# A GNN layer on eight cores: bias rows spread one by one behind the first keys, three dummy products after the first transposes, and new orders on four engines

## The chip, the cores and the metric

The kernel runs on the 8 cores of one Trainium2 chip. Every core gets 8 of the 64 graphs and all of the weights; nothing is exchanged between cores. The metric is the device time in microseconds of the slowest core. The profile is of one execution, and unless it says otherwise it shows the slowest core of that execution, core 5.

## The reference, cut to what matters

```python
nx = layernorm(x) * g1 + b1                     # x: 64 graphs, 128 nodes, 256 columns
q, k, v = nx @ Wq + bq, nx @ Wk + bk, nx @ Wv + bv   # 8 heads of 32
scores = where(adj, q @ k.T / sqrt(32), -1e9)
x = x + (softmax(scores) @ v) @ Wo + bo
nx = layernorm(x) * g2 + b2
out = x + gelu(nx @ W1 + b1) @ W2 + b2          # 256 -> 1024 -> 256
```

## The kernel before

A core works on its 8 graphs in 4 pairs (index i; a graph is g). The program is written out by hand: each engine has its own list of calls, run in that order, and semaphores tie the lists together. Nothing is reordered by a scheduler, so a call that waits holds back all that is written behind it on its engine.

Products are made from split operands: an fp32 matrix is kept as an upper part (`_hi`, rounded) and a lower part (`_lo`, the rest), and three products (hi by hi, lo by hi, hi by lo) are summed. For one pair the steps are:

- `pair_stats`, `variances` (VectorE, DVE), `inv_std` (GpSimd, POOL), `pair_norm` (DVE) give the normalised `nx`.
- `transposed` (TensorE, PE) turns it; `transposed_out` (ScalarE, ACT) scales it into `nt_sb`; `upper_half` (DVE) and `lower_half` (POOL) split it. The first pair has pieces of its own: `first_upper`, `first_transposed_out` (ACT), `first_halves`, `first_lower` (DVE).
- `project_upper` and `project_lower` (PE) make keys and queries, `values` the values. `project_lower` needs the lower half of `nt`, `project_upper` doesn't. `keys_out`, `queries_out` (ACT), `first_query_out`, `values_out` (DVE) take them out of the banks.
- `scores` (PE), `scores_out` (DVE), `exps` (ACT), `reciprocals` (DVE), `normalise` (POOL), `weights_transposed` (PE), two `weights_out` (ACT the first half, DVE the second), `weighted_values` (PE), `heads_out` (ACT), `out_projection` (PE), `residual` (DVE).
- The MLP: `stats_2`, `norm_2`, `transposed_2`, `n2_out`, `split_2`, `up`, `up_out`, `gelu`, `split_h`, `down`, `outputs`, and the output DMAs of SyncE.

The weights are split too: `weights_hi` (ACT), `weights_lo` (DVE or POOL), `mlp_upper` (DVE), `mlp_lower` (POOL). The three bias rows `bv`, `bo` and `b2` come as single rows and are spread over 128 partitions by products with a column of ones (`spread_biases`) and copied out by `bias_rows_out`; `values_out`, `add_out_bias` and `add_mlp_bias` read them. `warm_up(n)` issues n dummy products of the identity with itself; no result of them is read. `WARM = (10, 1, 2)` says how many stand ahead of the wait for `x`, behind it, and behind the spreads.

## Time and profile before

| | |
|---|---|
| three runs | 106.81, 106.80, 106.47 us; median 106.8 us |
| the profiled execution: its time | 106.55 us |
| its span on the slowest core | 104.8 us (1.75 us of the time lie around it) |
| spans of the eight cores | 103.5 to 104.8 us |
| TensorE busy on core 5 | 99.2 us, 95% of the span |
| VectorE, ScalarE, GpSimd busy | 76.3 us (73%), 74.7 us (71%), 53.4 us (51%) |
| chain that ended last | TensorE 75%, GpSimd 10%, ScalarE 4%, DMA 3% |

The span is from the first to the last instruction of a core. All 8 cores run the same program, so a row of one core can be held against the same row of another. A product of fp32 operands is two instructions in the profile, a product of split operands is one. Products overlap, so the time that one costs the queue is the distance from its start to the start of the next group, and not its duration.

### The profile page before, as it was taken

How to read it: one execution, taken by the hardware profiler on the slowest of the kernel's cores; microseconds unless marked ns; L12 is line 12 of the kernel's file. 1: busy time of each engine (PE TensorE's matmuls, PEld its weight loads, DVE VectorE, ACT ScalarE, POOL GpSimd, SP SyncE). 2: the span in 40 equal slices, each digit the busy share in tenths (PEclk: the TensorE clock that was granted, in tenths of full speed). 3: DMA queues.
4: the chain of work that ended last, by engine and by line, in shares of the span. 5: the costliest groups of instructions: out<-in, count | busy, mean ns of one | idle time of the engine just before them, and what ended most of it. 6: DMA issues, size and time to landing. Idle time of an engine off the chain costs nothing.

```text
span 104.8 us, 2790 instructions; the slowest of 8 cores (103.5 to 104.8 us)
## 1 busy us (share of the span) xinstructions
PE 99.2 (95%) x942; PEld 93.7 (89%) x942; DVE 76.3 (73%) x287; ACT 74.7 (71%) x243; POOL 53.4 (51%) x66
## 2 busy tenths in 40 slices
PE   4989999799999999999999999999999999999990
PEld 4947989798988999899899997999999999999990
DVE  0378469989999989999899897998455865302551
ACT  3337449999999997994599935919899859307900
POOL 3125369969969999939784969396200000000000
PEclk9995799999999999999999999999999999999999
DMA  2699998000000000000000000000000202000023
GB/s 56 203 236 270 287 321 283 11 3 0 0 6 0 0 6 3 0 0 9 0 3 0 0 0 6 0 6 0 3 0 0 100 22 85 0 0 0 0 87 119
DMA packets 5060, 5.57 MB, mean 53 GB/s; under 512 B 563, under 2 KB 4790, under 8 KB 5046
## 3 DMA queue, kind: packets, MB, share of 16 engines
q1 hardware_dynamic: 4630, 5.00, 15.8%
q10 hardware_dynamic: 416, 0.39, 1.1%
q8 instruction: 8, 0.13, 0.5%
q14 instruction: 6, 0.05, 0.2%
HBM read 4.34 MB, written 1.05 MB: 51 GB/s over the span
## 4 chain that ended last, share of the span: by engine, by line
PE 75%; POOL 10%; ACT 4%; DMA 3%; DVE 2%; issue 2%; POOLq 0%; DVEq 0%
PE bank L1070 22%; PE bank L1051 22%; PE bank L1009 7%; PE bank L986 6%; PE bank L916 4%; POOL pw L315 3%; PE bank L880 3%; DMA xs<-in_x 3%; POOL nt_lo L298 2%; PE bank L972 2%; POOL rstd L290 2%; PE bank L999 2%; PE bank L1023 2%; ACT nt_sb L425 2%; PE bank L922 2%
## 5 line engine op out<-in xcount | busy, mean ns | idle before, releaser
L456 ACT ACTIVATE pw<-pw,min_z 128x128 f32<-128x128 f32 x64 | 24.9, 398 | 2.7 <-DVE min_z L650 2.7
L721 DVE TENSOR_TENSOR h_lo<-h_sb,h_hi 128x256 fp32r<-128x256 f32 x32 | 15.1, 479 | 12.9 <-ACT h_sb L493 12.9
L315 POOL TENSOR_TENSOR pw<-pw,rinv 128x512 f32<-128x512 f32 x16 | 16.7, 1049 | 4.3 <-DVE rinv L658 4.0
L1070 PE MATMUL bank<-mlp_hi,h_hi 128*128 128x256 f32 x64 | 18.4, 288 | 0.2 <-ACT n_sb L475 0.2
L1051 PE MATMUL bank<-n_hi,mlp_hi 128*128 128x256 f32 x64 | 18.6, 291 | 0.0
L1051 PE MATMUL bank<-n_lo,mlp_hi 128*128 128x256 f32 x64 | 18.1, 283 | 0.0
L1070 PE MATMUL bank<-mlp_lo,h_hi 128*128 128x256 f32 x64 | 18.1, 283 | 0.0
L1051 PE MATMUL bank<-n_hi,mlp_lo 128*128 128x256 f32 x64 | 18.1, 283 | 0.0
L1070 PE MATMUL bank<-mlp_hi,h_lo 128*128 128x256 f32 x64 | 18.1, 283 | 0.0
L650 DVE CUSTOM_DVE_ANT_0 pw<-bank,mask_add 128x128 f32<-128x128 f32 x64 | 14.4, 282 | 0.0
L1070 PEld LDWEIGHTS bank<-mlp_hi,h_hi 128*128 128x128 f32 x64 | 12.3, 192 | 0.5 <-DVE h_lo L721 0.4
L456 ACT ACTIVATION_READ_ACCUMULATOR pw<-pw,min_z 128x1 f32 x64 | 12.6, 196 | 0.0
L1051 PEld LDWEIGHTS bank<-n_hi,mlp_hi 128*128 128x128 f32 x64 | 12.3, 192 | 0.1
L1070 PEld LDWEIGHTS bank<-mlp_lo,h_hi 128*128 128x128 f32 x64 | 12.3, 192 | 0.0
L1051 PEld LDWEIGHTS bank<-n_hi,mlp_lo 128*128 128x128 f32 x64 | 12.3, 192 | 0.0
L1070 PEld LDWEIGHTS bank<-mlp_hi,h_lo 128*128 128x128 f32 x64 | 12.3, 192 | 0.0
L1051 PEld LDWEIGHTS bank<-n_lo,mlp_hi 128*128 128x128 f32 x64 | 12.3, 192 | 0.0
L329 POOL TENSOR_TENSOR mlp_lo<-mlp_raw,mlp_hi 128x512 fp32r<-128x512 f32 x8 | 10.7, 1348 | 2.7 <-DVE mlp_hi L680 2.7
L489 ACT ACTIVATE h_hi<-bank,cols 128x256 fp32r<-128x256 f32 x16 | 7.7, 483 | 5.0 <-PE bank L1051 4.9
L986 PE MATMUL bank<-ident,pw 128*128 128x128 f32 x64 | 9.8, 276 | 0.8 <-POOL pw L315 0.6
L916 PE MATMUL bank<-nt_hi,wqkv_hi 128*128 128x256 f32 x32 | 9.5, 318 | 0.0
L493 ACT ACTIVATE h_sb<-bank,cols 128x256 f32<-128x256 f32 x16 | 7.8, 485 | 1.7 <-DVE h_lo L721 1.7
(88 smaller groups left out, 238.4 us busy)
## 6 DMA issues: line engine op xcount, KB each, us to landing
mlp_raw<-in_w SPq DMA_DIRECT2D x2, 1024.0 KB, 10.3
xs<-in_x SPq DMA_DIRECT2D x3, 256.0 KB, 6.6
out<-xs SPq DMA_DIRECT2D x3, 256.0 KB, 2.2
qkv_raw<-in_wk ACTq DMA_DIRECT2D x1, 256.0 KB, 3.7
qkv_raw<-in_wq SPq DMA_DIRECT2D x1, 256.0 KB, 5.2
qkv_raw<-in_wv SPq DMA_DIRECT2D x1, 256.0 KB, 5.3
wo_sb<-in_wo SPq DMA_DIRECT2D x1, 256.0 KB, 7.3
out<-xs SPq DMA_DIRECT2D x2, 128.0 KB, 1.7
```

The source lines that it names most:

```text
L315: nc.gpsimd.tensor_tensor(pw[:, u, hs, :], pw[:, u, hs, :], rinv[:, u, hs].unsqueeze(2).to_broadcast([P, HPT, S]), ALU.mult).then_inc(p_do ...
L329: nc.gpsimd.tensor_tensor(mlp_lo[:, n, part], mlp_raw[:, n, part], mlp_hi[:, n, part].bitcast(FP32), ALU.subtract)\
L456: nc.scalar.activation(pw[:, u, h, :], pw[:, u, h, :], ACT.Exp, bias=min_z[:, u, h:h + 1], scale=-1.0, accum_out=sums[:, u, h:h + 1]).then ...
L489: nc.scalar.activation(h_hi[:, n % HB, :], sums_of, ACT.Gelu, bias=b1_cols[:, f:f + 1]).then_inc(h_hi_done, 1)
L493: nc.scalar.activation(h_sb[:, n % 2, :], sums_of, ACT.Gelu, bias=b1_cols[:, f:f + 1]).then_inc(gelu_done, 1)
L650: nc.vector.tensor_tensor_reduce(out=pw[:, u, h, :], in0=s_ps[j][:, g % 2, k, :], in1=mask_add[:, g, :], scale=-SCALE, scalar=3e38, op0=AL ...
L721: nc.vector.tensor_tensor(h_lo[:, n % HB, :], h_sb[:, n % 2, :], h_hi[:, n % HB, :].bitcast(FP32), ALU.subtract).then_inc(h_lo_done, 1)
L916: nc.tensor.matmul(dst, w[:, n, k, m * P:(m + 1) * P], nt_hi[:, i % 2, k, :], start=(k == 0 and w is wqkv_hi), stop=False)
L986: mm = nc.tensor.transpose(pt_ps[:, h, :], pw[:, g % NB, HPT * k + h, :], ident[:, :])
L1009: mm = nc.tensor.matmul(wo_ps[:, b, :], oT[:, b, k, :], wo_sb[:, k, :], start=(k == 0), stop=(k == KT - 1))
L1051: mm = nc.tensor.matmul(up_ps(i, f), a[:, k, outs], b[:, i % 2, k, :], start=(n == 0), stop=(n == len(terms) - 1))
L1070: mm = nc.tensor.matmul(y_ps(i, j), a[:, n % HB, toks], b[:, f, :], start=(f == 0 and u == 0), stop=(f == FT - 1 and u == 2))
```

## The change

The first part is in the first microseconds. The spread of the bias rows is cut from two products (512 and 256 columns) into three of 256 columns, each with a semaphore of its own for its row; they move from ahead of the first keys to between the upper and the lower products of the first keys. The third takes the bank of the first, and so waits for the copy of it. The dummy products become 10 ahead of the transposes and 3 behind them. The second part is the order of calls on PE, DVE, ACT and POOL, nearly all of it up to the middle of the MLP. No arithmetic is added or removed.

```diff
-    WARM = (10, 1, 2)
+    WARM = (10, 3)
...
+        def rows_ps(n):
+            return bank[2 + n % 2][:, 0:H]
...
-        bias_in = sem("bias_in")
+        bias_in = [sem("bv_in"), sem("bo_in"), sem("b2_in")]
...
             def bias_rows_out(n):
                 act.wait_ge(rows_mm, n + 1)
-                if n == 0:
-                    nc.scalar.activation(bias_rows[:, 0:2, :], halves_of(2), ACT.Copy).then_inc(rows_done, 1)
-                else:
-                    nc.scalar.activation(bias_rows[:, 2, :], bank[3][:, 0:H], ACT.Copy).then_inc(rows_done, 1)
+                nc.scalar.activation(bias_rows[:, n, :], rows_ps(n), ACT.Copy).then_inc(rows_done, 1)
...
-            def spread_biases():
+            def spread_bias(n):
                 pe.wait_ge(ones_done, 1)
-                pe.wait_ge(bias_in, 48)
-                nc.tensor.matmul(bank[2][:, :], ones_one[:, :], bias_one[:, 0:2, :], start=True, stop=True)\
-                    .then_inc(rows_mm, 1)
-                nc.tensor.matmul(bank[3][:, 0:H], ones_one[:, :], bias_one[:, 2, :], start=True, stop=True)\
+                pe.wait_ge(bias_in[n], 16)
+                if n > 1:
+                    pe.wait_ge(rows_done, n - 1)
+                nc.tensor.matmul(rows_ps(n), ones_one[:, :], bias_one[:, n, :], start=True, stop=True)\
                     .then_inc(rows_mm, 1)
...
             pe.wait_ge(x_in[0], 16)
+            transposed(0)
             warm_up(WARM[1])
-            transposed(0)
-            spread_biases()
-            warm_up(WARM[2])
             project_upper(K, k_ps(0, 0), 0, 0)
             project_upper(K, k_ps(0, 1), 0, 1)
+            spread_bias(0)
+            spread_bias(1)
+            spread_bias(2)
             project_lower(K, k_ps(0, 0), 0, 0)
             project_lower(K, k_ps(0, 1), 0, 1)
...
+            scores(0, [0])
             transposed(1)
-            scores(0, [0])
             scores(0, [1])
```

On ACT, the first calls:

```diff
             weights_hi(K)
             first_upper()
+            first_transposed_out()
             weights_hi(Q)
             bias_rows_out(0)
             bias_rows_out(1)
-            first_transposed_out()
             keys_out(0, [0])
+            bias_rows_out(2)
+            keys_out(0, [1])
             weights_hi(V)
-            keys_out(0, [1])
             transposed_out(1)
```

On PE, around the last weights of the attention:

```diff
             up(1, 0)
+            weights_transposed(7, 0)
             up(1, 1)
-            weights_transposed(7, 0)
+            weights_transposed(7, 1)
             up(1, 2)
-            weights_transposed(7, 1)
+            weighted_values(3)
             up(1, 3)
             transposed_2(2)
-            weighted_values(3)
+            out_projection(3)
             down(0, 0)
-            out_projection(3)
```

What moves on DVE and POOL at the start is shown by rows below. Farther on, `mlp_lower(2)` and `(3)` move behind `normalise(5, 0)`, all four `add_mlp_bias` to the end of POOL's list, and `outputs(1)` behind `split_h(2, 7)`.

PE at the start of the program, before. `bank<-ident` is a dummy product, `bank<-ident,nx` a transpose of the first pair, `bank<-bias_one,ones_one` a spread, `nt_hi` by `wqkv` the upper products of the first keys and `nt_lo` by `wqkv_hi` the lower ones. A bracket names the semaphores that the row waits for.

```order
L885 MATMUL bank<-ident 128x128 [waits x0_in]
L906 MATMUL bank<-ident,nx 128x128 [waits nx_done]
L906 MATMUL bank<-ident,nx 128x128
L906 MATMUL bank<-ident,nx 128x128 [waits nx_done]
L906 MATMUL bank<-ident,nx 128x128
L890 MATMUL bank<-bias_one,ones_one 128x512 [waits bias_in,ones_done]
L892 MATMUL bank<-bias_one,ones_one 128x256
L885 MATMUL bank<-ident 128x128 x2
L916 MATMUL bank<-nt_hi,wqkv_hi 128x256 [waits hi0_done,wk_lo_done]
```

The same place in the change:

```order
L907 MATMUL bank<-ident,nx 128x128
L886 MATMUL bank<-ident 128x128 x3
L917 MATMUL bank<-nt_hi,wqkv_hi 128x256 [waits hi0_done,wk_lo_done]
...
L917 MATMUL bank<-nt_hi,wqkv_lo 128x256
L893 MATMUL bank<-bias_one,ones_one 128x256 [waits bv_in,ones_done]
L893 MATMUL bank<-bias_one,ones_one 128x256 [waits bo_in,ones_done]
L893 MATMUL bank<-bias_one,ones_one 128x256 [waits rows_done,b2_in,ones_done]
L923 MATMUL bank<-nt_lo,wqkv_hi 128x256 [waits lo_done] x4
```

Between the transposes and the upper keys stood 768 columns of spreads and two dummies; now there are three dummies, and the spreads stand between the upper and the lower keys.

DVE behind the first pair's halves, before (`stats` and `mv` are the second pair's statistics, `nx` its normalised rows, `q_sb` the first queries):

```order
L627 TENSOR_TENSOR nt_lo<-nt_sb,nt_hi 128x256 [waits hi0_done,nt0_done]
L592 BN_STATS stats<-xs 128x6 [waits x1_in]
L592 BN_STATS stats<-xs 128x6
L597 BN_AGGR mv<-stats 128x2 [waits stats_done] x2
L627 TENSOR_TENSOR nt_lo<-nt_sb,nt_hi 128x256 [waits hi1_done,nt1_done]
L674 TENSOR_TENSOR wqkv_lo<-qkv_raw,wqkv_hi 128x256 [waits wq_hi_done]
L605 TENSOR_SCALAR nx<-xs,mv,rstd 128x256 [waits rstd_done]
L605 TENSOR_SCALAR nx<-xs,mv,rstd 128x256
L632 TENSOR_SCALAR q_sb<-bank,cols 128x256 [waits q_mm] x2
L613 CAST nt_hi<-nt_sb 128x256 [waits nt0_done]
```

And in the change:

```order
L628 TENSOR_TENSOR nt_lo<-nt_sb,nt_hi 128x256 [waits hi0_done,nt0_done]
L628 TENSOR_TENSOR nt_lo<-nt_sb,nt_hi 128x256 [waits hi1_done,nt1_done]
L675 TENSOR_TENSOR wqkv_lo<-qkv_raw,wqkv_hi 128x256 [waits wq_hi_done]
L593 BN_STATS stats<-xs 128x6 [waits x1_in]
...
L633 TENSOR_SCALAR q_sb<-bank,cols 128x256 [waits q_mm]
L606 TENSOR_SCALAR nx<-xs,mv,rstd 128x256 [waits rstd_done]
L606 TENSOR_SCALAR nx<-xs,mv,rstd 128x256
L633 TENSOR_SCALAR q_sb<-bank,cols 128x256 [waits q_mm]
L593 BN_STATS stats<-xs 128x6 [waits x2_in]
```

The second lower half no longer stands behind the statistics of the second pair, and the normalisation of the second pair now stands behind the first query's copy.

POOL from the values' lower weights on, before (`xs<-xs,bias_rows` is `add_out_bias`, `pw<-pw,rinv` is `normalise`):

```order
L303 TENSOR_TENSOR wqkv_lo<-qkv_raw,wqkv_hi 128x512 [waits wv_hi_done]
L309 TENSOR_SCALAR mask_add<-adj_u 128x256 [waits adj_in]
L298 TENSOR_TENSOR nt_lo<-nt_sb,nt_hi 128x512 [waits hi1_done,hi0_done]
L322 TENSOR_TENSOR xs<-xs,bias_rows 128x512 [waits nx_done,rows_done]
L287 TENSOR_TENSOR var_eps<-mv,eps 128x2 [waits mv_done]
L290 TENSOR_TENSOR rstd<-var_eps,minus_half 128x2 [waits var_done]
L315 TENSOR_TENSOR pw<-pw,rinv 128x512 [waits rinv_done]
```

And in the change:

```order
L306 TENSOR_TENSOR wqkv_lo<-qkv_raw,wqkv_hi 128x512 [waits wv_hi_done]
L290 TENSOR_TENSOR var_eps<-mv,eps 128x2 [waits mv_done]
L293 TENSOR_TENSOR rstd<-var_eps,minus_half 128x2 [waits var_done]
L301 TENSOR_TENSOR nt_lo<-nt_sb,nt_hi 128x512 [waits hi1_done,hi0_done]
L312 TENSOR_SCALAR mask_add<-adj_u 128x256 [waits adj_in]
L318 TENSOR_TENSOR pw<-pw,rinv 128x512 [waits rinv_done] x2
```

Only the mask (0.4 us in the profile) now stands between the second pair's lower half and the first normalised weights; the bias is added later, and the third pair's rstd is made ahead of the lower half.

## Rows read from the trace of the kernel before

**Rows 1.** Span and mean granted TensorE clock by core.

```profile
core 0: 104.3 us, clock 1.000
...
core 2: 104.7 us, clock 0.983
...
core 4: 103.5 us, clock 1.000
core 5: 104.8 us, clock 0.984
core 6: 104.4 us, clock 1.000
```

**Rows 2.** Busy time by stretch, core 5: PE, PEld, DVE, ACT, POOL, PEclk, DMA.

```profile
8.30:11.50 3.20, 3.20 (x15) 2.92 (x14) 2.30 (x8) 1.58 (x4) 2.25 (x4) 0.50 0.93 254
20.00:102.00 82.00, 81.43 (x812) 77.95 (x812) 63.49 (x232) 63.41 (x210) 43.32 (x45) 1.00 0.03 10
```

**Rows 3.** The waits of PE on core 5: in total, times, longest.

```profile
PE bank L986 <- POOL pw L315: 0.6, 1, 0.6
...
PE bank L1070 <- ACT n_sb L475: 0.2, 1, 0.2
```

**Rows 4.** Timeline, core 5: start, length, instruction, idle before it.

```profile
6.28 0.76 PE L906 MATMUL bank<-ident,nx 128*128 128x128 f32 x4 [0.47 <-DVE nx L605]
...
12.67 0.28 PE L916 MATMUL bank<-nt_hi,wqkv_hi 128*128 128x256 f32 x1
...
12.88 0.49 DVE L632 TENSOR_SCALAR q_sb<-bank,cols 128x256 f32<-128x256 f32 x1 [0.87 <-PE bank L922]
...
15.61 1.30 POOL L298 TENSOR_TENSOR nt_lo<-nt_sb,nt_hi 128x512 fp32r<-128x512 f32 x1 [0.79 <-DVE nt_hi L613]
...
20.17 0.66 PE L986 MATMUL bank<-ident,pw 128*128 128x128 f32 x4 [0.57 <-POOL pw L315]
```

**Rows 5.** Timeline of PE, core 4, up to the second query.

```profile
6.03 0.76 PE L906 MATMUL bank<-ident,nx 128*128 128x128 f32 x4 [0.27 <-DVE nx L605]
6.72 1.12 PE L890 MATMUL bank<-bias_one,ones_one 1*128 1x512 f32 x2
7.68 0.59 PE L892 MATMUL bank<-bias_one,ones_one 1*128 1x256 f32 x2
8.21 0.71 PE L885 MATMUL bank<-ident 128*128 128x128 f32 x4
8.67 0.36 PE L916 MATMUL bank<-nt_hi,wqkv_hi 128*128 128x256 f32 x1
...
9.70 0.71 PE L922 MATMUL bank<-nt_lo,wqkv_hi 128*128 128x256 f32 x4
...
10.97 0.28 PE L916 MATMUL bank<-nt_hi,wqkv_hi 128*128 128x256 f32 x1
```

**Rows 6.** Timeline, core 0: DVE's upper half, PE's lower keys, second query.

```profile
7.48 0.54 DVE L618 TENSOR_SCALAR nt_hi<-bank,cols 128x256 fp32r<-128x256 f32 x1
...
10.74 0.62 PE L922 MATMUL bank<-nt_lo,wqkv_hi 128*128 128x256 f32 x3 [0.18 <-DVE nt_lo L627]
...
11.92 0.28 PE L916 MATMUL bank<-nt_hi,wqkv_hi 128*128 128x256 f32 x1
```

**Rows 7.** Timeline of POOL and DVE, core 4, seven microseconds on.

```profile
17.36 1.04 POOL L315 TENSOR_TENSOR pw<-pw,rinv 128x512 f32<-128x512 f32 x1
...
17.70 1.33 DVE L605 TENSOR_SCALAR nx<-xs,mv,rstd 128x256 f32<-128x256 f32 x2
```

**Rows 8.** Timeline of ACT, DVE and POOL, core 4.

```profile
10.21 0.47 ACT L443 ACTIVATE k_sb<-bank,cols 128x256 f32<-128x256 f32 x1 [1.00 <-PE bank L922]
10.59 0.62 ACT L418 ACTIVATE wqkv_hi<-qkv_raw 128x512 fp32r<-128x512 f32 x1
10.67 0.73 DVE L605 TENSOR_SCALAR nx<-xs,mv,rstd 128x256 f32<-128x256 f32 x2 [0.60 <-POOL rstd L290]
...
11.35 1.28 POOL L303 TENSOR_TENSOR wqkv_lo<-qkv_raw,wqkv_hi 128x512 fp32r<-128x512 f32 x1 [0.71 <-ACT wqkv_hi L418]
```

More of the change, by code:

```diff
@@ L355, in _ @@
             weights_lo(V, slice(0, 2))
+            inv_std(2)
+            lower_half(1)
             masks(1)
-            lower_half(1)
+            normalise(0, 0)
+            normalise(0, 1)
+            inv_std(3)
+            lower_half(2)
+            normalise(1, 0)
+            normalise(1, 1)
+            normalise(2, 0)
             add_out_bias(0)
-            inv_std(2)
-            normalise(0, 0)
+            mlp_lower(0)
+            add_out_bias(1)
+            normalise(2, 1)
             masks(2)
-            normalise(0, 1)
-            normalise(1, 0)
-            lower_half(2)
-            normalise(1, 1)
-            inv_std(3)
-            mlp_lower(0)
-            normalise(2, 0)
+            lower_half(3)
             mlp_lower(1)
-            normalise(2, 1)
-            mlp_lower(2)
-            lower_half(3)
             normalise(3, 0)
+            masks(3)
             normalise(3, 1)
@@ L376, in _ @@
             inv_std2(0)
+            normalise(4, 1)
+            normalise(5, 0)
+            mlp_lower(2)
             mlp_lower(3)
-            normalise(4, 1)
-            masks(3)
-            add_out_bias(1)
-            normalise(5, 0)
             normalise(5, 1)
             add_out_bias(2)
-            add_mlp_bias(0)
             inv_std2(1)
@@ L387, in _ @@
             normalise(6, 1)
-            add_mlp_bias(1)
+            add_out_bias(3)
             normalise(7, 0)
-            add_out_bias(3)
             normalise(7, 1)
-            inv_std2(2)
-            add_mlp_bias(2)
             mlp_lower(4)
             mlp_lower(5)
+            inv_std2(2)
             mlp_lower(6)
+            inv_std2(3)
             mlp_lower(7)
-            inv_std2(3)
+            add_mlp_bias(0)
+            add_mlp_bias(1)
+            add_mlp_bias(2)
             add_mlp_bias(3)
@@ L507, in _ @@
             exps(0, 1, 8)
+            exps(1, 0, 2)
             keys_out(1)
-            exps(1, 0, 2)
             exps(1, 2, 4)
             queries_out(1)
+            transposed_out(2)
             weights_out(0)
-            transposed_out(2)
             exps(1, 4, 8)
+            exps(2, 0, 7)
             weights_out(1)
-            exps(2, 0, 7)
+            queries_out(2)
             keys_out(2)
-            queries_out(2)
+            transposed_out(3)
             exps(2, 7, 8)
-            weights_out(2)
-            transposed_out(3)
             exps(3, 0, 1)
@@ L524, in _ @@
             exps(3, 1, 3)
+            weights_out(2)
             exps(3, 3, 8)
             exps(4, 0, 6)
+            exps(4, 6, 8)
             weights_out(3)
             keys_out(3)
-            exps(4, 6, 8)
             exps(5, 0, 3)
+            exps(5, 3, 4)
+            exps(5, 4, 5)
             queries_out(3)
-            exps(5, 3, 4)
             weights_out(4)
-            exps(5, 4, 5)
             heads_out(1)
@@ L537, in _ @@
             exps(5, 5, 8)
+            weights_out(5)
             exps(6, 0, 1)
             exps(6, 1, 2)
-            weights_out(5)
             exps(6, 2, 8)
+            weights_out(6)
             heads_out(2)
-            weights_out(6)
             n2_out(1)
@@ L547, in _ @@
             nc.scalar.activation(early[:, 1:2], ident[:, 0:1], ACT.Gelu)
+            weights_out(7)
             gelu(0, 0)
+            heads_out(3)
             gelu(0, 1)
-            weights_out(7)
+            gelu(0, 2)
             n2_out(2)
-            heads_out(3)
-            gelu(0, 2)
             gelu(0, 3)
@@ L559, in _ @@
             gelu(1, 0)
+            gelu(1, 1)
             n2_out(3)
-            gelu(1, 1)
             gelu(1, 2)
@@ L800, in _ @@
             stats_2(3)
+            scores_out(6, 1)
+            up_out(0, 0)
+            mlp_upper(4)
             variances_2(1)
-            up_out(0, 0)
             weights_out(5)
-            scores_out(6, 1)
+            reciprocals(6, 0)
             up_out(0, 1)
-            reciprocals(6, 0)
             up_out(0, 2)
@@ L854, in _ @@
             split_h(2, 0)
-            split_2(3)
             split_h(2, 1)
-            outputs(1)
             split_h(2, 2)
             split_h(2, 3)
+            split_2(3)
             split_h(2, 4)
@@ L863, in _ @@
             split_h(2, 7)
+            outputs(1)
             split_h(3, 0)
             split_h(3, 1)
+            outputs(2)
             split_h(3, 2)
@@ L871, in _ @@
             split_h(3, 7)
-            outputs(2)
             outputs(3)
@@ L1100, in _ @@
             values(1)
+            scores(1)
             weights_transposed(0, 1)
-            scores(1)
+            keys(2)
             weights_transposed(1, 0)
-            keys(2)
+            queries(2)
             weights_transposed(1, 1)
-            queries(2)
+            transposed(3)
             weighted_values(0)
             weights_transposed(2, 0)
-            transposed(3)
             values(2)
```

83 lines of the change are left out of this document (41 added, 42 removed).

## The prediction, made before the changed kernel was run

> **What bounds the kernel now.** I read the spans of all cores first, then PE's waits, then the clock by stretch, then the timeline of the first microseconds on an undisturbed core beside that of the slowest. The cores end within 1.3 us of each other, and two of them, cores 2 and 5, carry a mean granted clock of 0.983 and 0.984 and have the longest spans, 104.7 and 104.8 us [rows 1]. PE is the bound from 20 us to the end: 81.43 of 82 us busy [rows 2]. The waits that the view names behind the warm-up are 0.6 us for the first normalised weights and 0.2 us ahead of the first `down` [rows 3]. So new orders can save little in the later part, and what they can lose is larger. What is left is the first 13 us. There core 5's granted clock is 0.50, that is 1.2 GHz, from 8.3 to 11.5 us; from 20 us on it is 1.00, 2.4 GHz [rows 2]. Ahead of the fall PE had idled 0.47 us for `nx`, transposed, and begun the spreads of one row [rows 4].
>
> A measure that works on every core is the time from the first transpose to the first product of the second query. It is 12.67 - 6.28 = 6.39 us on core 5 [rows 4] and 10.97 - 6.03 = 4.94 us on core 4 [rows 5]. The difference of 1.45 us is what the fallen clock costs, and core 4's span is 1.3 us shorter [rows 1]. So the clock reaches the end nearly whole.
>
> **The change, part by part.** *Removed and added on PE at the start.* I price it on core 4, at full clock [rows 5]. The transposes take 6.72 - 6.03 = 0.69 us, the spreads 0.96 us for 512 columns and 0.53 for 256, two dummies 0.46, the upper keys 9.70 - 8.67 = 1.03, the lower keys and the first query together 10.97 - 9.70 = 1.27. In the change: transposes 0.69, three dummies at 0.23 make 0.69, upper keys 1.03, three spreads of 0.50 (between half of 0.96 and 0.53) make 1.50, lower keys and query 1.27. That is 5.18 us against 4.94: **+0.24 us**, for the dummy that came from ahead of the transposes, where PE idled, to behind them, where it doesn't. The dummies fill the time in which ACT and DVE make the upper halves that the first keys need, and no other product is ready then but the spreads; the loss is that these are still on the queue, at another place. The third spread waits for the copy of the first, which ACT makes while the second runs: I take 0 to 0.1.
>
> *The clock.* Between the end of dense dummies and the first keys there lay, on core 5, the idle 0.47, the transposes and the spreads. Now dummies and upper keys come between the transposes and the spreads, so that PE has full-height products ahead of the spreads as well as behind them. I take it that the fall goes on most cores. Then core 5 needs 5.18 instead of 6.39: **-1.21 us**, and its span would be 103.6. Both bounds are in the rows: -1.21 if no core falls, and about 0 if some core does.
>
> *The cores that were next.* With cores 2 and 5 mended, the slowest are those like core 0 (104.3) and core 6 (104.4) [rows 1]. On core 0 the upper half on DVE ends at about 7.95 [rows 6], behind a late weight, and the lower keys waited there for the second `nt_lo`, which stood behind the second pair's statistics: lower keys went on at 10.74, second query at 11.92. In the change `first_lower(1)` is ahead of the statistics. Upper keys from 8.0 to 9.03, spreads to 10.53, lower keys and query to 11.80: **-0.1 us**. So the slowest core comes to 104.3 where it was 104.8: **-0.5 us**.
>
> *The order behind the first query.* Times here are from the first product of the second query, T. `scores(0,[0])` now precedes the transposes of the second pair, on DVE `scores_out(0,0)` (four operations) precedes the cast of its upper half, and the statistics of the third pair precede both. Before, POOL's lower half ran from 15.61 - 12.67 = T + 2.9 to T + 4.2 [rows 4]. By the walk down the lists it now starts 1.2 later, at T + 4.1, and ends at T + 5.4, and PE, which reaches the lower second keys at T + 5.0, waits 0.4 us. In return the weights no longer stand behind `add_out_bias(0)`, as large as the 1.30 us of `nt_lo` [rows 4], and `inv_std(2)`, and the 0.6 us wait for them [rows 3] goes. PE comes to the first `weights_transposed` at about T + 7.4; before it was 20.17 - 12.67 = T + 7.5 [rows 4]. I take **-0.1**, with bounds of +0.5 and -0.6: all of the new wait without the old one's going, and the old one's going alone. What is late next, where POOL is late, is the same product.
>
> *The rest.* `mlp_lower(2)` and `(3)` end a good microsecond before `up(0,0)` asks; `outputs(1)` about 2 us before `down(3,0)` wants the bank; both cost nothing, and would cost what they overrun. With `out_projection(3)` ahead of `down(0,0)`, its eight products cover the copies of the third pair, and the 0.2 us wait [rows 3] should go; against it stands a wait for `weights_out(1)`, which ACT now does behind seven `exps`, of some 0.3 us. Sum 0, bounds -0.2 and +0.5.
>
> **The sum.** On the profiled execution: 106.55 - 0.5 - 0.1 = 105.95 us; rounded, 106.0. That execution is 0.25 below the median of the runs, 106.8, with which the result will be compared, so this is a gain of 0.7%.
>
> **The rivals.** *The clock falls all the same* (on some of the cores, there or elsewhere). For it: the idle time, the transposes and the spreads are still there, the idle time longer by one dummy; and one core is enough, since the slowest counts. Against it: no core has the spreads right behind the transposes any more. Price: 5.18 and the same 1.45 of clock give 6.63 on the fallen core against 6.39, so 106.55 + 0.24 - 0.1 = 106.7 us. The Trainium skill, TensorE: Matmul & The Clock Gate, "What's actually happening", says that the monitor behind the gate runs freely and is not reset by a kernel's start. By that rule the same program would fall on some cores and not on others, and the trace agrees: of eight cores with one program two fell.
>
> *DVE's `nx` collides with POOL's `wqkv_lo`*, the rival that ends slower. When POOL is at work on SBUF, DVE's `pair_norm` waits for it: two `nx` took 1.33 us with POOL's 17.36 to 18.40 across them [rows 7], and 0.73 without [rows 8]. In the change `pair_norm(1)` stands behind the first query's copy, and POOL's values' weights are made later, since ACT copies a bias row and both keys ahead of them. From the start L of the lower keys: ACT's first key at L + 0.51 (10.21 - 9.70) [rows 5, 8], then 0.38, 0.3 and 0.38 for key, row and key, then 0.76 up to POOL's start [rows 8]: L + 2.3. DVE: the query is ready at L + 1.27 + 0.21 (12.88 - 12.67) [rows 4, 5], the copy takes 0.48, so the first `nx` starts at L + 1.96 and the second 0.73 - 0.41 later, at L + 2.3. The second one is a tie. If POOL gets in first, the second `nx`, and behind it the transposes, the query's copy and the scores, wait for its 1.28 us. Then 104.3 + 1.25 + 1.75 is 107.3 us. It decides from some 0.05 us in favour of POOL. If DVE is first, POOL is 0.35 late, and the values with it, which the later wait for the lower half swallows. The Trainium skill, SBUF — State Buffer, "SBUF: two separate sides", says that the port pair of DVE and GpSimd is an exclusive lock held for the whole instruction, with the other fully blocked. By this rule the price is the whole 1.28 us; were the two to share, it would be some 0.3 and the rival would end within 0.3%. The trace agrees with the lock: 0.60 us more for DVE, where 0.70 of POOL's instruction was left.
>
> *The new orders gain more than I find*: both waits of [rows 3] go and nothing comes for them, 106.55 - 0.5 - 0.8 = 105.3 us. *They lose in the middle*: the bounds of +0.5 twice, less the clock, 106.55 - 0.5 + 1.0 = 107.0. *The start doesn't matter*, because PE is behind something else: excluded nearly, as the 1.45 us on core 5 reached its end.
>
> **How the numbers follow.** The forecast, 105.6 to 106.45, has 0.5; the clock falling anyway 0.18 (106.5 to 107.0); the collision 0.14 (107.0 to 107.5); more gain 0.08; loss in the middle 0.10, half of it above 107.12. Three tenths of a per cent, 0.32 us, is about what a measurement of this kernel can tell from no change. Faster than 106.48: 0.5 + 0.08 + 0.02 = 0.60. Within 0.3% (to 107.12): 0.16 + 0.05 = 0.21. Slower: 0.19. The range, from the larger gain to just into the collision, is 105.2 to 107.2.
>
> **What would show it.** The clock at 1.00 from the first transposes to the second pair on all cores, and spans closer together; 5.2 us from the first transpose to the second query on an undisturbed core; on core 0's like no wait of the lower keys for `nt_lo`; a wait of about 0.4 us at the lower second keys, for POOL's `nt_lo`, and none for `pw`. A pair of `nx` of over 1.2 us at about 12 us shows the collision. I am wrong if the clock falls on any core, if that tie goes to POOL, or if the walk down the lists missed a wait in the middle.

## The result: slower by 1.65%

The changed kernel took 108.5 us in the median (108.36 to 108.72, four runs), the kernel before 106.81 us on the same chip (106.47 to 106.83). The ratio is 1.0165, with an interval from 1.0139 to 1.0191: slower, and 1.3 us above the upper end of the predicted range. The profiled execution took 108.62 us, with a span of 106.8 us on its slowest core and 1.8 us around it. Five executions of over 116 us (one each of `a1`, `d1`, `e5`, `f3` and the kernel before), in which two to four cores ran at a mean clock under 0.88, are left out of all counts of cores below.

### The profile page after: what moved, and what is told of

It is laid out like the page before. It is cut to its first block, busy times and chain, and to the rows that moved or that the text cites. A ratio compares the mean times of both kernels' runs of the same rounds, so it can differ in the third digit from the quotient of the medians.

```text
span 106.8 us, 2798 instructions; the slowest of 8 cores (105.0 to 106.8 us)
## 1 busy us (share of the span) xinstructions
PE 100.6 (94%) x944; PEld 94.3 (88%) x944; DVE 77.2 (72%) x287; ACT 75.3 (71%) x244; POOL 54.3 (51%) x66
## 4 chain that ended last, share of the span: by engine, by line
PE 80%; ACT 7%; DMA 5%; DVE 3%; issue 1%; POOL 1%; ACTq 0%; POOLq 0%; DVEq 0%
PE bank L1052 22%; PE bank L1071 22%; PE bank L1010 6%; PE bank L987 6%; PE bank L917 6%; DMA qkv_raw<-in_wk 5%; ACT pw L456 4%; PE bank L1000 4%; PE bank L973 4%; PE bank L923 4%; PE bank L881 3%; PE bank L1024 2%; PE bank L893 2%; POOL nt_lo L301 1%; ACT pT L464 1%
## 5 line engine op out<-in xcount | busy, mean ns | idle before, releaser
L722 DVE TENSOR_TENSOR h_lo<-h_sb,h_hi 128x256 fp32r<-128x256 f32 x32 | 16.4, 533 | 9.1 <-ACT h_sb L493 8.5
L318 POOL TENSOR_TENSOR pw<-pw,rinv 128x512 f32<-128x512 f32 x16 | 17.2, 1082 | 6.0 <-DVE rinv L659 5.7
L917 PE MATMUL bank<-nt_hi,wqkv_lo 128*128 128x256 f32 x32 | 8.9, 298 | 0.0
```

The costliest lines, as they stand in the source:

```text
L318: nc.gpsimd.tensor_tensor(pw[:, u, hs, :], pw[:, u, hs, :], rinv[:, u, hs].unsqueeze(2).to_broadcast([P, HPT, S]), ALU.mult).then_inc(p_do ...
L722: nc.vector.tensor_tensor(h_lo[:, n % HB, :], h_sb[:, n % 2, :], h_hi[:, n % HB, :].bitcast(FP32), ALU.subtract).then_inc(h_lo_done, 1)
L917: nc.tensor.matmul(dst, w[:, n, k, m * P:(m + 1) * P], nt_hi[:, i % 2, k, :], start=(k == 0 and w is wqkv_hi), stop=False)
```

## The profile after

Spans and clocks by core, to be held against [rows 1]:

```profile
core 0: 106.1 us, clock 0.984
core 1: 105.1 us, clock 1.000
core 2: 106.8 us, clock 0.984
...
core 4: 105.0 us, clock 1.000
core 5: 106.5 us, clock 0.984
```

Two things are seen. The clock still falls, on three of eight cores (15 of 40 in five executions; before, 172 of 696 in the executions that ran beside the experiments). And the cores that keep their clock are slower too: their median span over all executions is 105.1 us against 103.9 before. Fallen cores have 106.5 against 104.8 to 104.9. So a fall cost 0.9 to 1.0 us before and costs 1.4 now.

The clock by stretch on core 2, which answers to [rows 2] (PE, PEld, DVE, ACT, POOL busy, PEclk, DMA):

```profile
8.20:10.20 2.00, 2.00 (x12) 1.43 (x10) 1.97 (x7) 1.35 (x3) 0.76 (x1) 1.00 1.04 288
...
10.40:13.80 3.40, 3.34 (x16) 3.04 (x17) 0.88 (x5) 1.98 (x5) 1.75 (x5) 0.67 1.02 304
```

Before, the clock was at 0.50 from 8.3 to 11.5 us, over the second spread and the keys. Now the upper keys and the spreads still have 2.4 GHz, and the fall lies over the lower keys, the first query and the first scores.

The head of PE on core 1, which keeps its clock; [rows 5] are the same head before. The first fence is PE, the second ScalarE, the third PE's weight loads:

```profile
6.54 0.67 PE L907 MATMUL bank<-ident,nx 128*128 128x128 f32 x4 [0.39 <-DVE nx L606]
7.05 0.83 PE L886 MATMUL bank<-ident 128*128 128x128 f32 x6
7.91 0.36 PE L917 MATMUL bank<-nt_hi,wqkv_hi 128*128 128x256 f32 x1
...
9.02 1.92 PE L893 MATMUL bank<-bias_one,ones_one 1*128 1x256 f32 x6
10.88 0.74 PE L923 MATMUL bank<-nt_lo,wqkv_hi 128*128 128x256 f32 x4
...
12.17 0.28 PE L917 MATMUL bank<-nt_hi,wqkv_hi 128*128 128x256 f32 x1
```

```profile
9.76 0.81 ACT L414 ACTIVATE bias_rows<-bank 128x256 f32<-128x256 f32 x2 [0.77 <-PE bank L893]
```

```profile
9.02 0.72 PEld L893 LDWEIGHTS bank<-bias_one,ones_one 1*128 1x128 f32 x4
10.25 0.29 PEld L893 LDWEIGHTS bank<-bias_one,ones_one 1*128 1x128 f32 x2 [0.51 <-issue]
10.88 0.53 PEld L923 LDWEIGHTS bank<-nt_lo,wqkv_hi 128*128 128x128 f32 x4 [0.33 <-issue]
```

From the first transpose to the second query it is 12.17 - 6.54 = 5.63 us, where 5.18 was predicted. The spreads hold PE for 10.88 - 9.02 = 1.86 us in place of 1.50: the third loads its weights at 10.25 only, after 0.51 us without a load, because the first copy starts 0.74 us behind the first spread and takes half of 0.81. PE's view of waits doesn't name this wait. The gap between rows does. On three of the five undisturbed cores the way is longer, 5.85 to 5.94 us, because transposes and dummies take 1.57 to 1.69 us in place of 1.37.

PE's waits on core 2, which answer to [rows 3]:

```profile
PE bank L907 <- DVE nx L606: 0.8, 1, 0.8
PE bank L923 <- POOL nt_lo L301: 0.4, 1, 0.4
PE bank L987 <- ACT pT L464: 0.3, 1, 0.3
PE bank L1000 <- DVE pT L665: 0.3, 1, 0.3
```

The wait of 0.6 us for `pw` and that of 0.2 for `n_sb` are gone. The first of these four rows is the idle time ahead of the first pair's transposes, which is there on seven of the eight cores, fallen or not (0.2 to 1.1 us); the `nx` of the second pair is named as a wait of PE on none. Further down on core 4, to be held against [rows 7, 8] (`nx` and the values' `wqkv_lo`), and then the same on core 2:

```profile
12.78 0.73 DVE L606 TENSOR_SCALAR nx<-xs,mv,rstd 128x256 f32<-128x256 f32 x2
13.20 1.43 POOL L306 TENSOR_TENSOR wqkv_lo<-qkv_raw,wqkv_hi 128x512 fp32r<-128x512 f32 x1 [1.51 <-ACT wqkv_hi L418]
...
18.01 0.74 PE L923 MATMUL bank<-nt_lo,wqkv_hi 128*128 128x256 f32 x4 [0.38 <-POOL nt_lo L301]
...
20.02 0.60 PE L987 MATMUL bank<-ident,pw 128*128 128x128 f32 x4
```

```profile
13.38 1.28 POOL L306 TENSOR_TENSOR wqkv_lo<-qkv_raw,wqkv_hi 128x512 fp32r<-128x512 f32 x1 [1.41 <-ACT wqkv_hi L418]
13.63 1.50 DVE L606 TENSOR_SCALAR nx<-xs,mv,rstd 128x256 f32<-128x256 f32 x2
```

The tie between DVE and POOL goes to DVE where the clock holds, and to POOL where it fell: there the second pair's `nx` take 1.50 us (1.50 and 1.68 on the other two fallen cores, 0.73 on all five others). So the later fall brings the collision with it.

## The experiments

Beside the times I counted how many cores lost their clock (a mean granted clock under 0.99), over all executions of a kernel and all eight cores. An unfallen core's way from the first transpose is cut at four places: first upper keys, first lower keys, first scores, first transposed weights.

### First set: head or orders

`a1`: the changed kernel with the old head.

```diff
-    WARM = (10, 3)
+    WARM = (10, 1, 2)
             pe.wait_ge(x_in[0], 16)
+            warm_up(WARM[1])
             transposed(0)
+            spread_biases()
+            warm_up(WARM[2])
...
-            spread_bias(0)
-            spread_bias(1)
-            spread_bias(2)
```

> The changed kernel with the head of the kernel before (both products that spread the biases, and one dummy product more, ahead of the first upper keys) and the new orders everywhere else. Theory H (the loss is in the head: 0.69 us more up to the second query, and the clock falls over lower keys, first query and scores instead of over the spread group): 106.8 to 107.2 us, since only about 0.4 us of the orders is left, and the clock falls over the spreads as before. Rival O (the orders behind the first query carry the loss): it stays above 108.0 us. A look at the parts: first transpose to second query 4.94 us on an undisturbed core by H.

Measured: 109.07 us in the median of four, three of them 108.26 to 109.52; ratio 1.0199 with the wide interval of 1.0131 to 1.0267. H failed as a whole. Of its cores 8 of 24 fell, and unfallen cores had 104.9 us, 1.0 over before: behind the old head the new orders make PE wait for the second pair's `nx` (0.4 us), for `nt_lo` (0.4), and twice 0.3 for `pT`. The price of the orders stayed mixed with falls until `f3`, below.

`a2`: the kernel before with the new head alone (`spread_bias` one by one behind the upper keys, three dummies, ScalarE's third copy between the keys).

```diff
-            spread_biases()
-            warm_up(WARM[2])
             project_upper(K, k_ps(0, 0), 0, 0)
             project_upper(K, k_ps(0, 1), 0, 1)
+            spread_bias(0)
+            spread_bias(1)
+            spread_bias(2)
```

> The kernel before with the new head alone: three dummy products behind the first transposes, three one-row spreads behind the upper keys, the third in the bank of the first; all later orders are those of before. Theory H: 107.9 to 108.3 us (0.7 us for the head on every core and some 0.7 more on cores whose clock falls). Rival O: 106.8 to 107.2 us. First transpose to second query 5.6 us on an undisturbed core by both.

Measured: 108.41 us, ratio 1.0165 (1.0136 to 1.0195), 12 of 32 fallen. The head alone is enough for the whole loss. So are the orders alone, by `a1`: the two parts don't add up to the loss of both.

`a3`: the third spread in a bank of its own, without its wait.

```diff
-            return bank[2 + n % 2][:, 0:H]
+            return bank[(2, 3, 5)[n]][:, 0:H]
...
-                if n > 1:
-                    pe.wait_ge(rows_done, n - 1)
```

> The changed kernel with the third spread in a bank of its own, so that it waits for no copy of ScalarE. If the 0.35 us by which the three spreads exceed the forecast 1.50 us (1.85 us on every core) are that wait: 108.1 to 108.3 us, with the group at 1.5 to 1.6 us. Rival (ScalarE's copies are what holds the first lower keys' evictions or the values anyway, or the lower keys wait for VectorE's split): the group shrinks, the second query stays where it is and the time stays at 108.5 us.

Measured: **106.73 us**, ratio 1.0018 (0.9987 to 1.0049). I had expected 0.3 us of gain and it was 1.8. None of 80 cores lost its clock:

```profile
8.90 1.56 PE L891 MATMUL bank<-bias_one,ones_one 1*128 1x256 f32 x6
10.39 0.74 PE L921 MATMUL bank<-nt_lo,wqkv_hi 128*128 128x256 f32 x4
```

The spreads now take 10.39 - 8.90 = 1.49 us, which is the predicted 1.50. The wait was worth 0.36 us by itself. The median span of undisturbed cores went from 105.1 to 104.5 us, and the rest of the 1.8 came with the clock, since the slowest core counts.

`a4`: the second pair in the old order, the head the changed one.

```diff
-            scores(0, [0])
             transposed(1)
+            scores(0, [0])
```

(On VectorE `pair_norm(1)` goes back ahead of `first_query_out(0)`, `upper_half(1)` ahead of `scores_out(0, 0)`, and the third pair's statistics behind both; on GpSimd `lower_half(1)` ahead of `inv_std(2)`.)

> The changed kernel with the second pair's work in the order of before: its transposes ahead of the first scores, its normalisation ahead of the first query's eviction, its upper half ahead of the first scores' eviction, its lower half ahead of the third pair's statistics on GpSimd. Theory O1 (the 0.4 us wait at the lower second keys comes from this order): 108.0 to 108.2 us, and the wait at the lower second keys goes. Rival (the first heads' softmax is what the first transposed weights wait for, so that the order of the second pair is hidden): 108.4 to 108.6 us.

Measured: 107.92 us, ratio 1.0124 (1.0095 to 1.0153), 13 of 32 fallen. The stretch from lower keys to the first transposed weights is 2.54 + 6.18 = 8.72 us in place of 2.12 + 7.02 = 9.14. The order of the second pair cost 0.4 to 0.6 us and not -0.1.

### Second set: what in the wait lets the clock fall

`c2` keeps the wait and fills it:

```diff
             spread_bias(1)
+            warm_up(2)
             spread_bias(2)
```

> The changed kernel, the third spread still waiting for ScalarE's copy, but with two full-height dummy products between the second spread and the third, so that TensorE works through the wait. Theory S (TensorE standing still for 0.35 us in the middle of the one-row products is what the clock falls after): no core falls, 107.0 to 107.3 us. Rival L (the length of the stretch from the first spread to the lower keys decides, whatever fills it): cores fall as in the changed kernel and it takes 108.4 to 108.8 us.

Measured: 108.8 us, ratio 1.0197 (1.0148 to 1.0246), 11 of 32 fallen. PE works through the wait for the copy, and cores fall as before. This alone isn't the end of S, because standing still didn't go altogether. PE's weight loads on core 6 show 0.33 us without a load behind the one-row products, twice:

```profile
9.84 0.52 PEld L886 LDWEIGHTS bank<-ident 128*128 128x128 f32 x4 [0.33 <-issue]
...
11.11 0.54 PEld L923 LDWEIGHTS bank<-nt_lo,wqkv_hi 128*128 128x128 f32 x4 [0.33 <-issue]
```

`c3` is `a3` with the third product made twice:

```diff
+                if n == 2:
+                    nc.tensor.matmul(rows_ps(n), ones_one[:, :], bias_one[:, n, :], start=True, stop=True)
                 nc.tensor.matmul(rows_ps(n), ones_one[:, :], bias_one[:, n, :], start=True, stop=True)\
                     .then_inc(rows_mm, 1)
```

> The changed kernel with the third spread in a bank of its own, no wait, and that spread made twice: four one-row products back to back, 2.0 us instead of 1.5. Theory S (standing still makes the fall): no fall, 107.1 to 107.3 us, the 0.5 us of the product added. Rival R (the one-row products themselves let the clock fall once their stretch is as long as the changed kernel's 1.85 us): cores fall and it takes 108.5 to 109.0 us.

Measured: 108.3 us, ratio 1.0136 (1.0086 to 1.0186), 12 of 32 fallen, with no wait for a copy; the one gap of 0.33 us behind the last one-row product is there in `a3` too, where no core falls. So S is wrong. Core 4, PE and then the clock by stretch:

```profile
9.04 1.13 PE L893 MATMUL bank<-bias_one,ones_one 1*128 1x256 f32 x4
10.01 0.59 PE L892 MATMUL bank<-bias_one,ones_one 1*128 1x256 f32 x2
10.44 0.59 PE L893 MATMUL bank<-bias_one,ones_one 1*128 1x256 f32 x2
10.96 0.74 PE L923 MATMUL bank<-nt_lo,wqkv_hi 128*128 128x256 f32 x4
```

```profile
10.40:11.60 1.20, 1.20 (x8) 0.84 (x8) 0.00 (x0) 0.28 (x2) 1.04 (x3) 1.00 0.99 277
11.60:14.00 2.40, 2.40 (x13) 2.20 (x12) 1.14 (x2) 1.53 (x4) 0.74 (x2) 0.54 0.99 300
```

`c4`, its control, has two full-height dummies in place of the repeated product:

```diff
             spread_bias(2)
+            warm_up(2)
```

> The control of the run with the doubled spread: the same kernel without a wait, with two full-height dummy products (0.46 us) behind the third spread in place of the repeated one. Both theories: no fall, 107.1 to 107.3 us. If cores fall here too, it is the time at which the lower keys come, not what fills the stretch, that decides (then 108.5 us).

Measured: 107.12 us, ratio 1.0039 (1.0018 to 1.0061), 0 of 80 fallen, though the lower keys come as late as in `c3`. So R holds: a fourth one-row product of 0.5 us brings falls on 3 of 8 cores, full-height products of 0.46 us on none. `c2` and `c4` have the same five products in another order: with the two dummies ahead of the last one-row product 11 of 32 cores fell, with both behind it none. From the first one-row product to the first full-height one behind the last it is 2.3 us in `c2`, 1.9 in `c3` and in the change, 1.5 in `a3` and `c4`. Whether this stretch decides, or the number of changes between one-row and full-height products, no run tells apart.

`c1` is `a3` and `a4` together.

> Both repairs in one kernel: the changed kernel with the third spread in a bank of its own and no wait for ScalarE, and the second pair's work in the order of before. Theory (each repair acts in its own stretch): first transpose to upper keys 1.37 us, to lower keys 2.61, to first scores 2.54, to the first transposed weights 6.18, to the end 85.0 us, in sum 97.7 us as on an undisturbed core of before, and no core's clock falls: 106.1 to 106.4 us, faster than before by 0.3 to 0.6 us. Rival (the wait for the normalised second pair or for its lower half comes back when the head is 0.36 us shorter): 106.7 us.

Measured: 106.52 us, ratio 0.998 (0.9955 to 1.0005), 0 of 96 fallen. The four stretches are the expected ones (1.37, 2.60, 2.54, 6.17), but from there to the end it is 85.1 to 85.5 us instead of 84.9: GpSimd's wait for `pw`, 0.5 us, is back, beside the two for `pT`. Not told from no change.

### Third set: fewer one-row products

`d1` is `c1` with one spread, `bv`; `bo` and `b2` come by a transfer behind the last weights. `d2` brings `bv` in that way too, behind `wv`.

```diff
+            for n, row in ((1, bo), (2, b2)):
+                sp.dma_start(bias_rows[:, n, :], row.partition_broadcast(P)).then_inc(bias_in[n], 16)
...
-            spread_bias(1)
-            spread_bias(2)
```

> The kernel of both repairs (c1) with one spread instead of three: only bv goes through TensorE, bo and b2 come by a transfer that writes them to all partitions, queued behind the last weights. Theory R (one-row products bring the fall, and otherwise only cost their 0.50 us each): no falls, upper to lower keys 1.61 us in place of 2.61, and 105.5 to 105.9 us if all of it reaches the end. Rival (VectorE and GpSimd hold the query's weights and the lower halves: wqkv_lo ends at 9.93 us and the first query waits for it): the 1.0 us turns into waits and it stays at 106.3 to 106.5 us.

> The same without any spread: bv too comes by a transfer to all partitions, queued behind the values' weights. Theory R: no one-row product, so no fall caused by them; upper to lower keys 1.1 us. If TensorE then waits for the lower half and the query's weights by up to 0.6 us, the time is that of the kernel with one spread (105.6 to 106.0 us). Rival (standing still brings the fall as one-row products do): cores fall in those waits and it takes 106.5 to 107.5 us.

Measured: 107.63 us, ratio 1.0071 (1.0041 to 1.0101), and 107.54, ratio 1.0105 (1.0046 to 1.0164); no core fell in either, so that `d2`'s rival is out. But both times lie outside all that I expected. The rival of `d1` was right in that the shorter head turns into a wait, and wrong in where and how much: the head is 0.9 us shorter, and all of that and more is lost at the next place, not at the first query but at the second pair's `nx`. In `d2` on core 5:

```profile
11.17 1.27 POOL L307 TENSOR_TENSOR wqkv_lo<-qkv_raw,wqkv_hi 128x512 fp32r<-128x512 f32 x1
11.24 1.66 DVE L604 TENSOR_SCALAR nx<-xs,mv,rstd 128x256 f32<-128x256 f32 x2 [1.29 <-POOL rstd L294]
...
12.73 0.67 PE L903 MATMUL bank<-ident,nx 128*128 128x128 f32 x4 [1.31 <-DVE nx L604]
```

POOL gets in 0.07 us ahead of DVE, and PE waits 1.31 us. It is the collision of the prediction's second rival, now on every core of `d1` and `d2`. Taking the spreads off PE and their copies off ScalarE brought it about.

`d3`: the kernel before with the spread of `bv` alone, in its old place.

> The kernel before with the spread of bv alone, in its old place behind the first transposes; bo and b2 come by the transfer to all partitions. Theory R: the falls of the kernel before (49 of 184 core-executions) go, its one-row products being 0.5 us instead of 1.5, and the head is up to 1.0 us shorter: 105.2 to 105.8 us. Rival (the falls of before come from something else, such as the pattern of the warm-up products): cores go on falling in about one of four and the slowest core stays 0.8 us over the others: 106.0 to 106.6 us.

Measured: 113.66 us, ratio 1.061 (1.0537 to 1.0684). This was a mistake of design. `add_out_bias(0)` stands early on GpSimd in the old order and waited for the late `bo`, and the first normalised weights behind it:

```profile
PE bank L982 <- POOL pw L317: 5.1, 1, 5.1
```

The row is core 5's; on the eight cores the wait is 4.7 to 6.3 us. Up to 20 us all eight held clock 1.00; behind this wait all eight fell (0.60 to 0.84 from 20 to 26 us). So a fall can follow on standing still alone. It is not what happened in the head.

### Fourth set: the same products at full height

`e4` is the changed kernel with spreads over all 128 rows, 127 of them zeros. The banks, the wait and the orders are untouched.

```diff
-        bias_one = sb("bias_one", [1, 3, H])
-        ones_one = sb("ones_one", [1, P])
+        bias_one = sb("bias_one", [P, 3, H])
+        ones_one = sb("ones_one", [P, P])
...
+            sp.wait_ge(bias_zero, 1)
-                sp.dma_start(bias_one[:, n, :], row.partition_broadcast(1)).then_inc(bias_in[n], 16)
+                sp.dma_start(bias_one[0:1, n, :], row.partition_broadcast(1)).then_inc(bias_in[n], 16)
...
+            nc.vector.memset(bias_one[:, :, :], 0.0).then_inc(bias_zero, 1)
```

> The changed kernel with full-height spreads: ones are 128x128, the bias row lies in row 0 of a tile of 128 rows that VectorE sets to zero at the start; the products, their banks, the wait for ScalarE and all orders are the changed kernel's. Theory R (rows in use are what counts: the one-row products let the clock fall): no falls, 107.0 to 107.3 us, with the group of spreads still 1.85 us. Rival S (TensorE standing still in the wait, or the changes of operands around it, makes the fall): cores fall as before, 108.4 to 108.7 us.

Measured: 106.77 us, ratio 1.0018 (0.9986 to 1.005), 0 of 80 fallen: 1.7 us better than the changed kernel. PE and its weight loads on core 0:

```profile
8.80 1.83 PE L897 MATMUL bank<-bias_one,ones_one 128*128 128x256 f32 x6
10.28 0.83 PE L927 MATMUL bank<-nt_lo,wqkv_hi 128*128 128x256 f32 x4
```

```profile
9.93 0.30 PEld L897 LDWEIGHTS bank<-bias_one,ones_one 128*128 128x128 f32 x2 [0.51 <-issue]
10.25 0.65 PEld L927 LDWEIGHTS bank<-nt_lo,wqkv_hi 128*128 128x128 f32 x4
```

The same 0.51 us without a load is there, and no core falls. (The edit also lets SyncE wait for the zeros ahead of the transfers behind them; in `e5` the first transpose still starts at 6.37 us in the median core, as before.) The second effect I had not expected: the weights of the lower keys load at once behind the third spread (10.23 to 10.25), where 0.33 us passed in the changed kernel, so that the group takes 1.48 us instead of 1.86.

`e5` is the same edit on the kernel before.

> The kernel before with full-height spreads, nothing else changed. Theory R: its falls (69 of 256 core-executions so far) go, so that the slowest core has the span of the undisturbed ones, 104.2 to 104.4 us, and the time is 106.0 to 106.3 us. Rival: the falls of the kernel before have another cause and stay, 106.7 us.

Measured: 106.09 us, ratio 0.9952 (0.9918 to 0.9987), 0 of 40 fallen. **Faster than before**, and the falls of the kernel before need the one-row form too.

`e1` (`d3` with the addition moved behind `inv_std(3)`) and `e2` (`d1` with the changed kernel's own orders):

```diff
-            add_out_bias(0)
             inv_std(2)
...
             inv_std(3)
+            add_out_bias(0)
             mlp_lower(0)
```

> The kernel before with the spread of bv alone, bo and b2 by the transfer to all partitions, and now the first out-bias addition on GpSimd behind the third pair's normalisation, so that nothing waits for the late transfer. Theory R: no falls, and the head's 1.0 us is partly taken by the wait for the lower half (0.8 us in d3): 105.8 to 106.4 us. Rival (the standing still of 0.8 us in the head lets cores fall): 106.7 to 107.5 us.

> The changed kernel with the spread of bv alone and its own orders (first query's eviction ahead of the second pair's normalisation, first scores ahead of the second transposes). If in d1 the order of before was what turned the shorter head into the 1.3 us wait for the normalised pair, that wait shrinks here: 106.0 to 106.6 us, no falls. Rival (the normalisation collides with GpSimd's split of the values' weights in either order, 1.66 us instead of 0.73): 107.0 to 107.6 us.

Measured: `e1` 107.54 us, ratio 1.0074 (1.0049 to 1.0099); `e2` 107.2 us, ratio 1.0049 (1.0019 to 1.0079); no falls. In `e1` PE waits 0.8 us for `nt_lo` and 1.8 us in two waits for `pw`; in `e2` 0.6 to 0.7 us for the second pair's `nx`. Neither order makes the shorter head pay.

### Last set: the best version, and the orders alone

`f1` is `c1` with full-height spreads, `f2` is `e5` once more, `f3` is `a1` with full-height spreads.

> The kernel of both repairs (c1: third spread in its own bank without a wait, second pair in the order of before) with full-height spreads. c1 gave 106.52 us; the group of spreads begins and ends nearer to its neighbours by some 0.3 us with full height (upper to lower keys 2.51 instead of 2.97 us in e4). If that reaches the end: 106.1 to 106.3 us. Rival (the later stages are paced by GpSimd, whose wait grew as the head got shorter, +0.2 to +0.4 us from the first transposed weights to the end): 106.5 us again.

> The kernel before with full-height spreads once more, in more rounds, to see whether it holds: 106.0 to 106.2 us and faster than before by 0.4 to 0.6%. Rival (the first result was a lucky one, its interval being 0.9918 to 0.9987): 106.5 to 106.7 us.

> The changed kernel with the head of the kernel before, as a1, and with full-height spreads, so that no fall covers the price of the new orders. Theory O (the new orders cost 0.6 to 0.9 us on every core behind the old head: first scores to first transposed weights plus lower keys to first scores 9.8 us in a1 against 9.1): 106.7 to 107.0 us, that is 0.6 to 0.9 us over the kernel before with full-height spreads. Rival (the orders cost nothing once the clock holds): 106.0 to 106.2 us.

Measured: `f1` 106.39 us, ratio 0.9957 (0.994 to 0.9973); **`f2` 105.93 us, ratio 0.9924 (0.99 to 0.9948)**; `f3` 107.11 us, ratio 1.0044 (1.0019 to 1.0069). No core fell in any. `f1` came out between its two expectations, and isn't the best: the old orders and the old place of the spreads, with full height, are. The spans of `f2` are as close together as I had predicted for the change:

```profile
core 0: 104.0 us, clock 1.000
core 1: 103.8 us, clock 1.000
core 2: 103.6 us, clock 1.000
```

`f3` against `f2` is the price of the new orders behind the old head, with every clock held: 1.18 us, over the 0.6 to 0.9 that I expected. On core 4 of `f3` PE waits 0.73 us for `nx` alone:

```profile
13.37 0.67 PE L913 MATMUL bank<-ident,nx 128*128 128x128 f32 x4 [0.73 <-DVE nx L612]
```

## Why the prediction was wrong

**The sum as measured.** With all clocks held the change costs 106.77 - 105.93 = 0.84 us (`e4` against `f2`), or 0.68 against `e5` at 106.09, the same kernel as `f2` in `e4`'s own set. One-row spreads, with the falls that follow and the gaps at their edges, cost the kernel before 106.8 - 105.93 = 0.87 us and the changed one 108.5 - 106.77 = 1.73. The difference of these, 0.86, and the 0.84 make the 1.7 us; they do so by the way they are formed, so this splits the loss and doesn't test it. In the profiles the clock-free part lies in two places: from the first transpose to the first transposed weights the median core needs 13.1 us in `e4` and 12.8 in `f2`, and from there to the end 85.0 and 84.7.

**The clock: the step that failed first.** "I take it that the fall goes on most cores" was wrong; 15 of 40 fell where 1 in 4 had. I reasoned that full-height work on both sides of the spreads would hold the clock. `a3` shows how near that was: with three spreads in 1.49 us no core falls. But the change makes them 1.86 us, and `c3` and `e4` show that the one-row form is what matters there. The rival "the clock falls all the same" was the right case and was priced at 106.7 us, since I let the fall cost the same as before. Up to the second query that was right, 12.99 - 6.34 = 6.65 us on core 2 for the 6.63 of the price. But the fall moved from the second spread and the keys to the lower keys, query and scores, and goes on behind the second query:

```profile
12.99 0.41 PE L917 MATMUL bank<-nt_hi,wqkv_hi 128*128 128x256 f32 x1
...
21.66 0.60 PE L987 MATMUL bank<-ident,pw 128*128 128x128 f32 x4
```

From there to the first transposed weights it is 8.67 us, where undisturbed cores need 7.85. Before, core 5, a fallen one, needed 20.17 - 12.67 = 7.50 and core 4 7.48. So a fall costs 1.4 instead of 0.9 to 1.0 us. It also hands the tie between `nx` and `wqkv_lo` to POOL, so that this rival came true on the fallen cores only. Its price was too high: the pair of `nx` took 0.77 us more (1.50 for 0.73), where I had all of POOL's 1.28.

**The third spread's wait: mis-sized.** I took 0 to 0.1 us, and it was 0.36. The copy doesn't run "while the second runs": on core 1 it starts 0.24 us behind the end of the first spread (9.76, and 9.02 + 0.50 for the spread), takes 0.41, and PE's load follows 0.08 us later. Without this small term no core fell, and it was worth 1.8 us together (`a3`).

**The rest of the head: right on cores like core 1.** Transposes and dummies took 1.37 us (1.38 predicted; up to 1.69 on three others), upper keys 1.11 (1.03), the spreads without the wait 1.49 (1.50), lower keys and query 1.29 (1.27). The wait of the lower keys on cores like core 0 did go; the third spread's took its place, so that 5.63 us and more stand against 11.92 - 6.37 = 5.55 on core 0 before, where I had -0.1.

**The order behind the first query: wrong in sign.** Both waits came out as walked: 0.38 us for POOL's `nt_lo`, none for `pw`. But from T to the first `weights_transposed` core 4 needs 20.02 - 12.17 = 7.85 us, and 18.45 - 10.97 = 7.48 before: +0.37 for the predicted -0.1. The walk counted waits and not borders. `scores(0,[0])`, transposes and `scores(0,[1])` as three groups instead of two took 14.91 - 12.17 = 2.74 us up to the values, against 13.32 - 10.97 = 2.35. `a4`, with the old order there, gained 0.58 us, and `f3`, with every clock held, puts all the new orders behind the old head at 1.18.

**The middle.** No 0.3 us wait for `weights_out(1)` was named; instead PE waits 0.3 us each for `pT` from ACT and from DVE. From the first transposed weights to the end the median core needs 85.0 us against 84.9, and with full-height spreads on both sides (`e4`, `f2`) 85.0 against 84.7. Both lie within the bounds of the "rest", -0.2 and +0.5. Which of the moves there costs the 0.3 was not taken apart.

**Open.** Why the kernel before, with 1.5 us of one-row products right behind the transposes, falls on 1 core in 4, while `a3`, with as much behind the upper keys, falls on none, was not taken apart. That a fall in the head needs the one-row form in both is shown (`e4`, `e5`); what else it needs is not. One candidate is in the rows: the idle time of PE ahead of the first transposes, which the prediction named and no run changed by itself. In us, from the profiled executions with the new head in which cores fell (0 where the row shows none):

| | fallen cores | the others |
|---|---|---|
| the change | 0.64, 0.82, 1.11 | 0, 0.20, 0.39, 0.56, 0.90 |
| `a2` | 0.43, 0.61, 1.00 | 0, 0, 0, 0, 0.34 |
| `a4` | 0.55, 0.67 | 0, 0.24, 0.35, 0.41, 0.50, 0.54 |
| `c2` | 0.76, 0.98 | 0, 0, 0.26, 0.28, 0.32, 0.41 |
| `c3` | 0.49, 0.61, 0.76, 0.91 | 0, 0.24, 0.46, 0.47 |

The 14 fallen cores all idled 0.43 us or more, and so did six that kept their clock; of the 20 that idled less, none fell. The change had made this time longer by taking a dummy product away from it. It isn't enough: in `a3` and `c4`, with the shorter stretch of one-row products, cores idled up to 0.46 and 1.03 us and none fell. With the old head a core fell without any (core 2 before). A run with the dummy product back ahead of the transposes would test it.

## What to carry to other kernels

A one-row product cost PE as much time here as a full one, and on some cores the clock besides. Where zeros in the other rows are cheap, give it all 128, and try this before moving it to another place. A short wait that the view of waits doesn't name (a gap between weight loads) can cost several times its length if it tips the clock (0.36 us here, 1.8 in all), and a clock that falls can turn a tie behind it. Count the borders between kinds of products when an order is changed, not only the waits; and when work is taken off the bounding engine, look for the tie that is decided anew a microsecond later.

## What the runs showed of the hardware

- A product of 1x256 and one of 128x256 took the same time, 374 and 379 ns a pass. Yet four one-row products between full ones brought falls on 12 of 32 cores (`c3`), three with two full-height ones behind them on none of 80 (`c4`), and three of full height in the changed kernel on none of 80 (`e4`).
- From one-row products to full-height ones 0.33 us passed without a weight load, and 0.02 us when both had 128 rows. The Trainium skill, TensorEngine Tiling (Array Packing), "Key Properties", says that changing the tiling mode drains TensorE. The trace agrees with such a drain, if a one-row product counts as another mode, which no run here shows by itself.
- With 4.7 to 6.3 us of standing still all eight profiled cores fell (`d3`); with gaps of 1.3 us (`d2`) none of 40 did.
- A pair of `nx` that met POOL's `wqkv_lo` took 1.50 us (the change, core 2) or 1.66 (`d2`, core 5), and ended 0.46 us behind it; alone a pair takes 0.73.
